# A fused decoder layer: the next group's x is normalised, turned and projected behind the attention's first row

## What was changed

VectorE: `normed_x` moves from behind `shift(1)` to ahead of `shift(0)`; the four scaled copies of the turned x (`turned_xhat`) move from ScalarE to VectorE, behind `shift(1)`; the copy of C's rows comes behind `normed_ao(0)`. TensorE: `turn_xhat` moves ahead of row 0's product with V, the C and delta projections behind it, and TensorE waits there for the two copies of their results before it goes on to row 1; the dt projection is halved around the last row's `turn_ao` and `project_ao`, and the B projection stays last. ScalarE: the copy of delta moves behind the exponentials of row 1. The store of C's rows to memory moves ahead of the loads of the shared expert's weights, and delta has another buffer.

```diff
@@ -127,7 +127,7 @@
         xhat = dA[:, :, :, :].rearrange("p c b t -> p c (b t)")
         xD = hC
         xnT = v_tok[:, 0, :, :]
-        delta = hs[:, 2, :]
+        delta = xg[:, 1, 0:TG]
         yT, qT = dtT, dtT
         ctxT = v_tok[:, 0, :, :]
         kT = uT
@@ -320,11 +320,15 @@
 
                 sp.dma_start(c_bc[:, slot, :], row.unsqueeze(0).to_broadcast([P, TG])).then_inc(c_in[slot], 16)
 
-            def first_c(g):
+            def write_c(g):
 
                 sp.wait_ge(c_rows_done, g + 1)
                 sp.dma_start(c_dram[0:NS, :], c_rows).then_inc(c_out, 16)
                 sp.wait_ge(c_out, 16 * (g + 1))
+
+            def first_c(g):
+
+                sp.wait_ge(ao_ready, GB * g + 1)
                 for slot in range(AHEAD):
                     load_c(c_dram[slot], slot)
 
@@ -390,6 +394,8 @@
                 for c in range(KV):
                     for j in range(HPG):
                         sp.dma_start(kT[j * DH:(j + 1) * DH, c, :], k_one[c * DH:(c + 1) * DH, :]).then_inc(k_spread, 16)
+                if more:
+                    write_c(i + 1)
                 load_gu(1, 0)
                 load_down(0)
                 if more:
@@ -413,6 +419,7 @@
                 (tau[:, :], a["tau"][:, :]), (k128[:, :], a["k128"][:, :]),
             ):
                 sp.dma_start(dst, src).then_inc(weights_in, 16)
+            write_c(0)
             first_c(0)
             sp.wait_ge(xg_zero, 1)
             for t in range(TILES):
@@ -617,14 +624,21 @@
                 pe.wait_ge(xhat_done, GB * (g + 1))
                 turn(xhat, (0, 1, 2, 3), xhT_ready)
 
-            def project_x(g):
+            def project_c(g):
 
                 pe.wait_ge(xn_done, DC * (g + 1))
                 k_sum(bank(1)[0:NS, :], lambda k: w_xproj[:, k, P + NS:], lambda k: xnT[:, k, :]).then_inc(proj_ready, 1)
                 k_sum(bank(0), lambda k: w_xproj[:, k, 0:P], lambda k: xnT[:, k, :]).then_inc(proj_ready, 1)
+
+            def project_dt(g, tiles):
+
                 pe.wait_ge(delta_done, g + 1)
-                for c, k in enumerate((2, 3, 4, 5)):
+                for c, k in tiles:
                     mm(bank(k), w_dt[:, c * P:(c + 1) * P], delta, start=True, stop=True).then_inc(z_ready, 1)
+
+            def project_b(g):
+
+                pe.wait_ge(c_rows_done, g + 1)
                 for b in range(GB):
                     r = k_sum(bank(0)[:, b * NS:(b + 1) * NS], lambda k: xnT[:, k, b * P:(b + 1) * P],
                               lambda k: w_xproj[:, k, P:P + NS])
@@ -731,6 +745,9 @@
                         project_ao(b - 1)
                     if b == 0:
                         pe.wait_ge(v_done, i + 1)
+                    if b == 0 and more:
+                        pe.wait_ge(s_added, HPG * (bb + 2))
+                        turn_xhat(i + 1)
                     for c in range(KV):
                         pe.wait_ge(pt_done, KV * bb + c + 2)
                         if c == 2:
@@ -740,14 +757,18 @@
                             r = mm(bank(6 + c // 2)[:, o:o + DH + 1], pT[:, c, j * P:(j + 1) * P], v_sb[:, b, c, :],
                                    start=True, stop=True)
                     r.then_inc(ao_ready, 1)
+                    if b == 0 and more:
+                        project_c(i + 1)
+                        pe.wait_ge(delta_done, i + 2)
+                        pe.wait_ge(c_rows_done, i + 2)
                 pe.wait_ge(s_added, HPG * GB * (i + 1))
                 if more:
-                    turn_xhat(i + 1)
+                    project_dt(i + 1, ((0, 2), (1, 3)))
                 turn_ao(GB - 1)
                 project_ao(GB - 1)
                 if more:
-                    project_x(i + 1)
-                    pe.wait_ge(c_rows_done, i + 2)
+                    project_dt(i + 1, ((2, 4), (3, 5)))
+                    project_b(i + 1)
                     pe.wait_ge(b_tok_done, i + 2)
                 pe.wait_ge(x2_done, GB * (i + 1))
                 turn(x1, (6, 7, 0, 1), x2T_ready)
@@ -779,7 +800,9 @@
 
             pe.wait_ge(first_in, 16 * FIRST_LOADS)
             turn_xhat(0)
-            project_x(0)
+            project_c(0)
+            project_dt(0, ((0, 2), (1, 3), (2, 4), (3, 5)))
+            project_b(0)
             turn_u(0)
             start_y(0)
             pe.wait_ge(weights_in, 16 * WEIGHT_LOADS)
@@ -882,16 +905,17 @@
                 act.wait_ge(c_out, 16 * (g + 1))
                 act_fn(k_one[:, :], bank(0), ACT.Copy).then_inc(k_done, 1)
 
-            def turned_xhat(g, chunks=range(DC)):
-                for c in chunks:
+            def turned_xhat(g):
+                for c in range(DC):
                     act.wait_ge(xhT_ready, DC * g + c + 1)
                     act_fn(xnT[:, c, :], bank(c), ACT.Identity, scale=chan[:, 0, c:c + 1],
                            bias=chan[:, 1, c:c + 1]).then_inc(xn_done, 1)
 
-            def project_x(g):
+            def take_delta(g):
                 act.wait_ge(proj_ready, 2 * g + 2)
                 act_fn(delta, bank(0), ACT.Copy).then_inc(delta_done, 1)
 
+            def take_dt(g):
                 for c, k in enumerate((2, 3, 4, 5)):
                     act.wait_ge(z_ready, DC * g + c + 1)
                     act_fn(dtT[:, c, :], bank(k), ACT.Abs, bias=chan[:, 2, c:c + 1]).then_inc(z_abs, 1)
@@ -997,15 +1021,13 @@
                 turned_probs(0, (2, 3))
                 for b in range(1, GB):
                     softmax_exp(b)
+                    if b == 1 and more:
+                        take_delta(i + 1)
                     turned_ao(b - 1)
                     turned_probs(b)
-                if more:
-                    turned_xhat(i + 1, (0, 1))
                 turned_ao(GB - 1)
                 if more:
-                    turned_xhat(i + 1, (2, 3))
-                if more:
-                    project_x(i + 1)
+                    take_dt(i + 1)
                     softplus_exp(i + 1)
                 for c, k in enumerate((6, 7, 0, 1)):
                     act.wait_ge(x2T_ready, DC * i + c + 1)
@@ -1029,7 +1051,8 @@
             act.wait_ge(first_in, 16 * FIRST_LOADS)
             act_fn(a_neg[:, :, :], a_neg[:, :, :], ACT.Exp).then_inc(a_exp, 1)
             turned_xhat(0)
-            project_x(0)
+            take_delta(0)
+            take_dt(0)
             softplus_exp(0)
             softplus_log(0)
             turned_u(0)
@@ -1199,11 +1222,21 @@
                 dve.wait_ge(x_in, 16 * (g + 1))
                 norm(number, x_raw, xhat, xhat_done)
 
-            def take_bc(g):
+            def turned_xhat(g):
+
+                for c in range(DC):
+                    dve.wait_ge(xhT_ready, DC * g + c + 1)
+                    v.tensor_scalar(xnT[:, c, :], bank(c), chan[:, 0, c:c + 1], chan[:, 1, c:c + 1],
+                                    ALU.mult, ALU.add).then_inc(xn_done, 1)
+
+            def take_c(g):
 
                 dve.wait_ge(proj_ready, 2 * g + 1)
                 v.memset(dA[:, :, :, 0:1], 0.0)
                 v.tensor_copy(c_rows, bank(1)[0:NS, :]).then_inc(c_rows_done, 1)
+
+            def take_b(g):
+
                 dve.wait_ge(b_tok_ready, g + 1)
                 v.tensor_copy(b_tok[:, :, :], bank(0)[:, 0:GB * NS].rearrange("p (b n) -> p b n", b=GB)).then_inc(b_tok_done, 1)
 
@@ -1297,14 +1330,18 @@
                     dve.wait_ge(wo_ready, i * GB + b + 1)
                     v.tensor_tensor(x1[:, b, :], bank(7), x1[:, b, :], ALU.add).then_inc(wo_used, 1)
 
+                if more:
+                    dve.wait_ge(cT_ready, DC * (i + 1))
+                    n0 = n0 + 1
+                    normed_x(n0, i + 1)
                 shift(0)
                 values(i)
                 shift(1)
                 if more:
-                    dve.wait_ge(cT_ready, DC * (i + 1))
-                    n0 = n0 + 1
-                    normed_x(n0, i + 1)
+                    turned_xhat(i + 1)
                 normed_ao(0)
+                if more:
+                    take_c(i + 1)
                 for b in range(1, GB):
                     if b + 1 < GB:
                         shift(b + 1)
@@ -1314,7 +1351,7 @@
                 dve.wait_ge(wo_used, GB * (i + 1) + 1)
                 norm(n0 + 1, x1, x1, x2_done)
                 if more:
-                    take_bc(i + 1)
+                    take_b(i + 1)
                 dve.wait_ge(lg_ready, i + 1)
                 v.tensor_copy(lg[:, :, :], bank(4)[:, 0:GB * E].rearrange("p (b e) -> p b e", b=GB)).then_inc(lg_done, 1)
                 dve.wait_ge(lg_done, i + 1)
@@ -1359,7 +1396,8 @@
             dve.wait_ge(first_in, 16 * FIRST_LOADS)
             dve.wait_ge(a_exp, 1)
             v.tensor_scalar(a_neg[:, :, :], a_neg[:, :, :], -1.0, None, ALU.mult)
-            take_bc(0)
+            take_c(0)
+            take_b(0)
             dt_and_u(0)
             turned_u(0)
             group(0, False)
```

## The computation

```python
# the scan: x (32, 128, 512)
xn = (x - mu) / jnp.sqrt(var + 1e-05) * norm_w + norm_b
delta, B_ssm, C_ssm = jnp.split(xn @ x_proj_w.T, [128, 192], axis=-1)
delta = jax.nn.softplus(delta @ dt_proj_w.T + dt_proj_b)
h = jnp.exp(dt * A) * h + dt * b * xt;  y = (h * c).sum(states)   # for each token
x1 = layernorm(x + (y + x * D_param) @ out_proj_w.T)
# the attention: a sequence has 128 queries and 128 keys
scores = Q @ K.T / sqrt(32) + slope * (k - q);  out = softmax(scores) @ V @ Wo
x2 = layernorm(x1 + out)
# the experts: shared one for every token, the best 2 of 8 by the router
x3 = layernorm(x2 + shared(x2) + experts(x2))
```

## Where the time went without the edit

| What | Value |
|---|---|
| median time | 4150.27 us |
| the profiled execution's own time | 4147.38 us |
| its span in the profile | 4145.7 us |
| busy share of the span: TensorE, VectorE, ScalarE, GpSimd | 92%, 78%, 75%, 69% |
| share of the chain of waits (the chain of work that ended last): TensorE, issue, VectorE, GpSimd, ScalarE | 62%, 13%, 8%, 7%, 6% |
| mean granted TensorE clock, of full speed | 0.965 |
| product with V, rows 0, 1, 2, 3 of the third group | 6.88, 3.66, 3.66, 3.65 us |
| scores of rows 0, 1, 2, 3 of that group on TensorE | 1.17, 1.17, 2.09, 1.17 us |
| norm of x on VectorE, first to last instruction, there | 7.21 us |
| end of row 3's product with V there, start of the second norm's transposes | 1462.56, 1484.84 us |

### Profiler output for the unedited kernel

The page is one execution under the profiler, slowest core; times in us unless marked ns, Lnnn a source line. Parts: engine busy times, 40 slices in busy tenths (PEclk is TensorE's granted clock), DMA queues, the critical chain, the costliest instruction groups (busy, mean ns, idle before and its releaser), DMA issues.

```text
span 4145.7 us, 88951 instructions
## 1 busy us (share of the span) xinstructions
PE 3833.1 (92%) x24432; PEld 2868.2 (69%) x24432; DVE 3229.9 (78%) x4138; ACT 3094.4 (75%) x5465; POOL 2860.1 (69%) x2237
## 2 busy tenths in 40 slices
PE   6888999989999899998999999999999989999885
PEld 4665678866788668875688666886678866888542
DVE  6996589974999659995799848997599974999522
ACT  6996599945999459983799647995599945999311
POOL 5996189952999339982599817996289952999300
PEclk9999999999999999999999989999999999999997
DMA  4112044431445214442244413444144431444255
GB/s 143 53 53 69 13 137 152 152 114 36 145 152 156 80 57 153 152 139 67 93 153 151 136 46 112 153 152 129 37 130 152 152 108 51 144 153 140 69 177 178
DMA packets 199259, 480.60 MB, mean 116 GB/s; under 512 B 40336, under 2 KB 43152, under 8 KB 182544
## 3 DMA queue, kind: packets, MB, share of 16 engines
q1 hardware_dynamic: 186640, 435.93, 33.3%
q0 software_dynamic: 12416, 42.21, 3.0%
HBM read 407.73 MB, written 61.93 MB: 113 GB/s over the span
## 4 chain that ended last, share of the span: by engine, by line
PE 62%; issue 13%; DVE 8%; POOL 7%; ACT 6%; DMA 1%; DVEq 1%; POOLq 0%; ACTq 0%; SPq 0%
PE ps L589 13%; PE ps L578 12%; PE ps L498 11%; PE ps L481 10%; POOL hC L1424 6%; PE ps L515 6%; DVE hs L1230 4%; PE ps L740 3%; ACT v_tok L914 2%; PE ps L728 1%; PE ps L490 1%; DMA xg<-xs_dram 1%; PE ps L537 1%; ACT dA L874 1%; DVE pG L1116 1%
## 5 line engine op out<-in xcount | busy, mean ns | idle before, releaser
L1424 POOL TENSOR_TENSOR hC<-hs,c_bc 128x512 f32<-128x512 f32 x2048 | 2547.4, 1307 | 173.2 <-DVE hs L1230 153.6
L1230 DVE TENSOR_TENSOR_SCAN hs<-dA,ps 128x512 f32<-128x512 f32 x2048 | 2359.2, 1202 | 104.5 <-PE ps L589 60.3
L914 ACT ACTIVATE v_tok<-x1T,b_tok 128x512 f32<-128x512 f32 x2048 | 1408.3, 713 | 52.0 <-PE ps L589 48.2
L874 ACT ACTIVATE dA<-dtT,a_neg 128x508 f32<-128x508 f32 x2048 | 1402.0, 709 | 21.2 <-issue 13.4
L578 PE MATMUL ps<-ident,hC 128*128 128x128 f32 x8192 | 1245.4, 275 | 47.8 <-POOL hC L1424 13.4
L589 PEld LDWEIGHTS ps<-ident,v_tok 128*128 128x128 f32 x8192 | 968.7, 141 | 461.5 <-issue 291.1
L589 PE MATMUL ps<-ident,v_tok 128*128 128x128 f32 x8192 | 1244.8, 275 | 46.2 <-DVE hs L1230 30.7
L578 PEld LDWEIGHTS ps<-ident,hC 128*128 128x128 f32 x8192 | 943.2, 140 | 121.1 <-POOL hC L1424 115.7
L498 PE MATMUL ps<-w_gu,x2T 128*128 128x512 f32 x1216 | 622.8, 612 | 0.8 <-DVE acc L1126 0.8
L1438 POOL TENSOR_TENSOR v_tok<-alibi,negm 128x2048 f32<-128x2048 f32 x32 | 144.7, 4522 | 376.3 <-DVE hs L1283 310.4
L515 PE MATMUL ps<-w_down,hT 128*128 128x512 f32 x548 | 287.2, 613 | 10.8 <-ACT hT L848 8.0
(11 more groups left out here) (162 smaller groups left out, 3034.4 us busy)
## 6 DMA issues: line engine op xcount, KB each, us to landing
c_bc<-c_dram SPq DMA_DIRECT2D x512, 256.0 KB, 3.4
w_gu<-in_gu SPq DMA_DIRECT2D x128, 1024.0 KB, 7.0
w_down<-in_down SPq DMA_DIRECT2D x118, 512.0 KB, 3.9
xg<-xs_dram SPq DMA_DIRECT2D x120, 260.0 KB, 3.9
ys_dram<-pbc SPq DMA_DIRECT2D x110, 256.0 KB, 3.4
x_raw<-in_x SPq DMA_DIRECT2D x8, 1024.0 KB, 7.8
dA<-in_ctx SPq DMA_DIRECT2D x8, 1024.0 KB, 5.4
uT<-k_one SPq DMA_DIRECT2D x128, 64.0 KB, 2.0
```

What stands on the lines that cost most here:

```text
L874: act_fn(dA[:, c, :, 1:P], dtT[:, c, :].rearrange("p (b t) -> p b t", b=GB)[:, :, 1:P], ACT.Exp, scale=a_neg[:, c, bass.ds(n, 1)]).then_in ...
L914: act_fn(v_tok[:, slot, b, :], u_tok[:, b, :], ACT.Copy, scale=b_tok[:, b, bass.ds(n, 1)]).then_inc(v_act, 1)
L1230: v.tensor_tensor_scan(hs[:, c, :], dA[:, c, :, :].rearrange("p b t -> p (b t)"), bank(4 + (DC * j + c) % 3), 0.0, ALU.mult, ALU.add).then ...
L1424: g_.tensor_tensor(hC[:, c, :], hs[:, c, :], c_bc[:, j % AHEAD, :], ALU.mult).then_inc(hc_done, 1)
```

## Forecast, written ahead of the run

TensorE was taken to bound the kernel in a tail. Per group 1.0 + 9.9 - 3.2 - 7.6 + 1.3 = 1.4 us, in seven groups 10 us: 4160 us, between 4140 and 4188.

## On the chip

Slower: a run takes 0.82% more time than it did.

The changed kernel takes 4187.75 us, the median of 5 runs (4177.4 to 4191.09), beside 4150.27 us for the kernel before on the same chip (5 runs, 4136.27 to 4156.34). The ratio is 1.0082 with a 95% interval of 1.0066 to 1.0098: slower by 0.8%, or 37.5 us.

A forecast was written before the change was run, and what follows sets the result against it.

The forecast's parts named there:

- the top of the range: Whole kernel: 4188 us; nearest case, the clock low as long as before and projections partly at half speed, gave 4185 us.
- TensorE bounds the tails, and moved work is worth the waits that it fills or opens: Tails: TensorE's chain runs nearly without a gap, so moving its work gains or costs only waits and clock.
- The end shrinks by 7.6 us and not by more, and a wait of 2.6 us opens: Behind row 3: 5.5 of 8.1 us before the second norm's end are filled; 2.6 us wait, stretch 7.6 us shorter.
- 9.9 us come to row 0: Behind row 0: 1.94 us of transposes, 7.28 of projections and 0.7 of waiting for delta are added.
- The norm ahead of the first scores costs 1.0 us: Row 0: a 7.2 us norm on VectorE now stands ahead of the first scores, +1.0 us.
- The dense transposes bring the clock back, 3.2 us: Row 0: sixteen transposes ahead of the product with V restore the clock sooner, -3.2 us; the least certain term.
- After the new wait the clock will be low for the transposes, +1.3: Behind the last row: the clock is probably low for the second norm's transposes after the wait, +1.3 us.
- The forecast's own second case: Row 0: clock low as long as before, projections partly at half speed; about 5 us per group, 4185 us.

## Looking back

### Why the prediction was right, and which term was off

The prediction gave 4160 us, between 4140 and 4188, slower as the likeliest side (0.56), and a loss of 1.4 us in each of seven groups. The kernel took 4187.75 us, 37.5 us more than before, or 5.4 us per group. The side was right; the size was less than a third of the measured one. The time lies 0.25 us inside the top of the range, and that it does is luck: the top stood for another course of the clock than the one that came.

**The main cause of the outcome.** 9.2 us of TensorE work (x's transposes 1.94 us, the C and delta projections 7.28) went from behind the attention's last row to row 0, where TensorE had hardly a wait to put it into. Behind the last row only 7.3 us came back, because the second norm on VectorE and the copy behind it end at the same distance from the last output projection as ever: TensorE waits 3.14 us for them now, and then runs sixteen transposes at half the clock. With the C projection alone (3.65 us, with its copy and store) put back into that wait, the kernel took 4150.21 us, the same as before (ratio 0.9993, 0.9977 to 1.0008), with the delta projection still in row 0. With the wait filled by three matmuls of constants and nothing put back it took 4169.38 us. So about 18 of the 37.5 us come back once TensorE doesn't stand still in that wait, some 10 of them over the sixteen transposes and the wait behind them, and the other 19 once the wait holds work that row 0 then need not do.

**TensorE bounds the tails, and moved work is worth the waits that it fills or opens.** This was right. Over the seven tails the work at full clock changed by -0.27 us each; the 5.73 us that each grew by are 2.91 us of idle time and 3.09 us of clock.

**The end shrinks by 7.6 us and not by more, and a wait of 2.6 us opens.** Right: it shrank by 7.3 us (19.38 to 12.08), and the wait is 3.14 us. The 0.5 us that were missed are the copy of B, which VectorE makes behind the norm and for which TensorE waits as well.

**9.9 us come to row 0.** Right: 9.1 us more work and a wait of 0.69 us for the copy of delta.

**The norm ahead of the first scores costs 1.0 us.** Nearly: VectorE took up the first scores 1.97 us after TensorE began them (1417.63 to 1419.60), before it was 1.23, so 0.7 us later; as idle time of TensorE 0.4 us of it is left on average (4.81 less 3.69, less the 0.69 of the wait for delta).

**The dense transposes bring the clock back, 3.2 us.** The mechanism was right and the term was the one that was mis-sized. The product with V did fall from 6.88 to 3.83 us. But the transposes that brought the clock back ran at the low clock themselves (3.62 us in place of 1.94), and it fell once more behind the product with V, at the start of the projections (8.96 us in place of 7.28). From row 0's scores to its output projection, the loss to the clock went from 6.14 to 4.61 us: 1.5 us back and not 3.2. Then, in rows 1 to 3, where the forecast had nothing, 4.53 us were lost in place of 2.13. Most of that is a new fall in row 1, which stands in each of the seven tails (1.95 us on average; the kernel before lost nothing there in any of them). It belongs to the projections in row 0: with both of them put back behind the last row no tail has it, and with the C projection alone put back all seven do.

**After the new wait the clock will be low for the transposes, +1.3.** The right mechanism, a little too small: 1.7 us at the transposes. In the router's stretch behind them the mean loss is 0.5 us more, which the forecast left out, but between 1.71 and 5.22 us from tail to tail that is not clear of chance. Filling the wait brought the transposes from 3.25 to 3.68 us down to 1.97 in each of the seven tails. In the Trainium skill, the page "TensorE: Matmul & The Clock Gate", section "What's actually happening", says that a hardware block sets the clock "based on how busy the PE has been recently"; the pair of runs with the wait open and filled agrees, 0.50 and 1.00 granted over the same transposes. The new fall in row 1 is not of this kind: there the clock fell though TensorE's records show no idle time (the last section has the rows).

All the clock terms together: the forecast had -1.9 us per group (-3.2 + 1.3), the tails show +3.1. That 5.0 us is more than the whole gap of the forecast (1.4 forecast, 5.73 measured), the rest of the terms having been too high by 0.7. The forecast's own second case, clock low for as long as before and about 5 us per group, 4185 us, is the size that came, by another way: not one long stretch of low clock in row 0, but shorter ones, above all in row 1 and at the end.

**What stays open.** With the norm and the transposes moved and both projections left behind the last row, the kernel took 4164.74 us (ratio 1.0033, 1.0018 to 1.0048), more than with the delta projection moved as well. Its profiled execution was the fastest of eight, 4150.79 us, and doesn't show the excess. It does show a new wait of 1.17 us behind the last row with a low clock after it (an output projection of 5.09 us in place of 3.70), which is made up for in row 0 in four of the seven tails and not in the other three. The other seven executions ran at a lower granted clock (0.961 to 0.964, and 0.966 in the fastest), which goes with about half of the excess; in which stretches they lost it no trace shows. So the costs of the parts don't add up simply, and the 18 and 19 us above are differences of whole kernels. Open as well is why row 1's product with V is followed by a fall of the clock once a projection stands in row 0, and not before.

### What to carry to other kernels

On an engine that bounds a stretch, work taken out of one place gives back only what the next wait of that engine leaves: add up what stays ahead of that wait, compare it with the chain on the other engine (here 8.1 us of norm and 0.5 of copy against 5.5 us of TensorE work left), and move no more than the difference. Where work is moved into a place without waits, its whole length is paid. Price a new wait on TensorE with what follows it at half clock, and expect moved matmuls to shift the places where the clock is low further on, too (here 1.95 us in row 1); a wait that can't be avoided is worth filling with real work, and in this kernel it was worth 18 us even to fill it with useless work.

### What was not expected of the hardware

Three matmuls whose result nobody reads made the kernel 18 us faster (4187.75 to 4169.38 us), with no other change.

Nor does the clock follow TensorE's idle time alone. In the third tail of the changed kernel it fell behind row 1's product with V, with no idle time ahead of it, just as it did behind row 2's product, where a wait of 1.08 us stands in between:

```profile
1455.38 3.69 PE L757 MATMUL ps<-v_sb,c_bc 128*128 128x33 f32 x32
...
1459.00 2.09 PE L715 MATMUL ps<-uT,dtT 32*128 32x128 f32 x32
...
1472.54 1.11 PE L722 MATMUL ps<-ident,pbc 128*128 128x128 f32 x4 [1.08 <-DVE pbc L1326]
...
1485.27 0.60 PE L722 MATMUL ps<-ident,pbc 128*128 128x128 f32 x4
```

The scores behind row 1's product take 2.09 us, and row 2's took 1.17 us at full clock. The four transposes behind row 2's product take 1.11 us, and 0.60 where the same four stand behind row 3's product and half the dt projection. The product with V, 32 matmuls of 128x33, is ahead of each of these falls, so the wait of 1.08 us alone is not shown to be the cause of any; the kernel before has nearly the same wait (1.07 us) and the same 1.11 us behind row 2.

And work without a pause need not bring the clock back. In the kernel before, row 0's product with V, the scores and the transposes behind it kept TensorE busy for 11.41 of 11.41 us, and the granted clock stayed at 0.50 over all of it:

```profile
1419.55:1430.96 11.41, 11.41 (x77) 10.96 (x76) 10.32 (x32) 6.44 (x19) 2.69 (x1) 0.50 0.00 0
```
